# Block 0 of an attention and ternary MLP layer: W_fc's loads, the transposes, the sums of gelu and the order of the projection are rearranged

### What does this kernel compute?

```python
# x: 16 x 2048 x 1024, one head; softmax over an axis of length 1, so the weights are 1
# and attention reduces to the sum of v over the keys, then w_o
values = jnp.einsum('bhqk,bhkd->bhqd', softmax(attn_logits, axis=1), v)
...
# ternary weights: gamma = mean(|W|) + EPS; sign(W/gamma) * min(round(|W/gamma|), 1)
h = jnp.einsum('btd,hd->bth', x, absmean(W_fc))      # 1024 -> 4096
h = jax.nn.gelu(h, approximate=False)
h = layernorm(h, ln_w, ln_b)                         # over the 4096
return jnp.einsum('bth,dh->btd', h, absmean(W_proj)) # 4096 -> 1024
...
x = x + attn(layernorm(x))
x = x + ffn(layernorm(x))
```

### Which lines change?

In the front part w_v is loaded by ScalarE's queue during the token sums, w_o goes to buffers of its own, and 14 of W_fc's 16 pieces wait for nothing. ScalarE scans 27 of W_fc's 32 tiles (12 of them before block 0's normalisation), VectorE 5. Block 0 is transposed by TensorE and copied out of PSUM by ScalarE and VectorE. Statistics of the token sums are taken two groups at a time. In block 0 GpSimd keeps S1 and S2; the W_proj scan is shared half and half and spread over 25 tiles instead of 22. Block 0's proj takes groups 0, 1 and 2 for each weight tile, then the matmuls of the bias rows, then group 3. The epilogue adds its other terms first and the projection last, and the very last group is done in two halves.

```diff
-SCAN0, SCAN1 = 1, 23
+SCAN0, SCAN1 = 1, 26
-def scan_on_dve(t):
-    return t % 4 == 1
-J_GP = 25
-J_QP = 27
+def scan_on_act(t):
+    return t % 2 == 1
+J_GP = 27
+J_QP = 29
+K_V = 11
+K_ABS = 6
...
             for k in range(16):
-                if k >= 8:
-                    sync.wait_ge(v_wa, 2 * (k - 8) + 2)
+                if k >= 14:
+                    sync.wait_ge(v_wa, 2 * (k - 14) + 14)
                 sync.dma_start(out=WF[:, 2 * k:2 * k + 2, :],
...
-            for gr in range(4):
-                transposes(gr)
...
+            for j in range(NJ):                     # gpsimd
+                gpsimd.wait_ge(a_gelu, j + 1)
+                if j == 0:
+                    gpsimd.tensor_copy(out=S1[:], in_=GT[j % 2][:]).then_inc(g_s1, 1)
+                else:
+                    gpsimd.wait_ge(g_s1, j)
+                    gpsimd.tensor_tensor(out=S1[:], in0=S1[:], in1=GT[j % 2][:], op=OP.add).then_inc(g_s1, 1)
+                gpsimd.wait_ge(a_sq, j + 1)
...
+                    gpsimd.tensor_tensor(out=S2[:], in0=S2[:], in1=GSQ[:], op=OP.add).then_inc(g_s2, 1)
...
+            def abs_f(k):                           # scalar
+                scalar.wait_ge(d_wf[k], 16)
+                for j in range(2 * k, 2 * k + 2):
+                    if j % 2 == 0 and k >= K_V:
+                        continue
...
+                    scalar.activation(out=P[n % 2], in_=WF[:, j, :], func=AF.Abs,
+                                      accum_out=pscan[:, j:j + 1]).then_inc(a_scf, 1)
...
+            for k in range(K_ABS):
+                abs_f(k)
+            scalar.wait_ge(v_rc2, 1)
...
+            for k in range(K_ABS, 16):
+                abs_f(k)
...
                     scalar.wait_ge(p_fc, c + 1)
                     if c >= 2:
                         scalar.wait_ge(v_g, c - 1)
+                        if c < 34:
+                            scalar.wait_ge(g_s1, min(c - 1, 32))
                     scalar.activation(out=GT[c % 2][:], in_=F[j % 4], func=AF.Gelu,
...
-                    if c >= 1:
-                        scalar.wait_ge(v_s2, c)
+                    if 1 <= c <= NJ:
+                        scalar.wait_ge(g_s2, c)
...
+                        for c in range(4):          # tensor, block 0's transposes
+                            d = 4 * h + c
+                            last = tensor.matmul(out=F[u % 3][:, 128 * c:128 * c + 128],
+                                                 lhsT=HL(g)[:, sp, 128 * d:128 * d + 128], rhs=ident16[:],
+                                                 start=True, stop=True, skip_group_check=True)
...
+                if b == 0:
+                    O = [P[0], P[1], FB[:, 0:1024]]
+                    tensor.wait_ge(v_tp, 1)
+                    for j in range(NJ):
+                        tensor.wait_ge(v_g, j + 1)
+                        tensor.wait_ge(v_qp, j + 1)
...
+                        for tg in range(3):
+                            for s in range(2):
+                                for hh in range(2):
+                                    last = tensor.matmul(out=O[tg][:, 512 * hh:512 * hh + 512],
+                                                         lhsT=G[:, j, s, 128 * tg:128 * tg + 128],
+                                                         rhs=QP[:, j, 512 * hh:512 * hh + 512],
...
+                    for j in range(NJ):
+                        for hh in range(2):
+                            last = tensor.matmul(out=F[2 + hh][0:6, :], lhsT=LW[:, j, :],
+                                                 rhs=QP[:, j, 512 * hh:512 * hh + 512],
...
+                    halves = [(0,), (1,)] if n == 31 else [(0, 1)]
...
+                    for hh in range(2):             # epilogue of the last group
+                        c = slice(512 * hh, 512 * hh + 512)
+                        vector.wait_ge(p_proj, 32 + hh)
+                        vector.scalar_tensor_tensor(out=xe[:, c], in0=ps[:, c], scalar=r3c[:, tg:tg + 1],
+                                                    in1=xe[:, c], op0=OP.mult, op1=OP.add).then_inc(v_pf, 1)
```

More of the change, by code:

```diff
@@ L133, in build_nc @@
         d_ring = [sem(f"d_ring{k}") for k in range(4)]
-        d_wa = [sem(f"d_wa{k}") for k in range(8)]
+        d_wv = [sem(f"d_wv{k}") for k in range(4)]
+        d_wo = [sem(f"d_wo{k}") for k in range(4)]
         d_wf = [sem(f"d_wf{k}") for k in range(16)]
@@ L188, in _ @@
             for k in range(4):
[L189 to L193, removed]
+                WO, h = (WO0, k) if k < 2 else (WO1, k - 2)
+                sync.dma_start(out=WO[:, 2 * h:2 * h + 2, :],
+                               in_=wog[2 * k:2 * k + 2].rearrange("c p d -> p c d")).then_inc(d_wo[k], 16)
             for k in range(16):
-                if k >= 8:
-                    sync.wait_ge(v_wa, 2 * (k - 8) + 2)
+                if k >= 14:
+                    sync.wait_ge(v_wa, 2 * (k - 14) + 14)
                 sync.dma_start(out=WF[:, 2 * k:2 * k + 2, :],
@@ L204, in transposes, with scanned @@
                                              in_=HL(gr)[:, s, :]).then_inc(d_tr[gr % 2], 16)
-            for gr in range(4):
-                transposes(gr)
+            def scanned(q):
+                sync.wait_ge(a_scp if scan_on_act(q) else v_scp, q // 2 + 1)
             for t in range(32):
@@ L211, in _ @@
                 else:
[L212 to L216, removed]
+                    scanned(t - 4)
                 r = 16 + t
@@ L220, in _ @@
                 if u < 4:
[L221 to L225, removed]
+                    scanned(28 + u)
                 else:
@@ L264, in _ @@
                 gpsimd.dma_start(out=XE[gr][:], in_=xg[gr, :, :]).then_inc(d_xe[gr], 16)
-            for gr in range(32):
-                gpsimd.wait_ge(v_out, gr + 1)
+            for gr in range(31):
+                if gr < 3:
+                    gpsimd.wait_ge(v_rest, gr + 1)
+                else:
+                    gpsimd.wait_ge(v_pf, gr + 1)
                 gpsimd.dma_start(out=og[gr, :, :], in_=XE[gr % 2][:]).then_inc(d_out[gr % 2], 16)
@@ L270, in _ @@
                     gpsimd.dma_start(out=XE[gr % 2][:], in_=xg[gr + 2, :, :]).then_inc(d_xe[gr % 2], 16)
-            for k in range(2):
-                gpsimd.wait_ge(d_out[k], 16 * 16)
+            for hh in range(2):
+                gpsimd.wait_ge(v_pf, 32 + hh)
+                gpsimd.dma_start(out=og[31, :, 512 * hh:512 * hh + 512],
+                                 in_=XE[1][:, 512 * hh:512 * hh + 512]).then_inc(d_out[1], 16)
+            gpsimd.wait_ge(d_out[0], 16 * 16)
+            gpsimd.wait_ge(d_out[1], 16 * 17)
         @block.scalar
@@ L303, in stats @@
                 scalar.activation(out=r3, in_=rc3, func=AF.Sqrt).then_inc(a_r3, 1)
-            scalar.preload_act_table(AF.Sqrt)
[L306 to L318, removed]
+            def abs_f(k):
[3 more added lines that the diff above has]
+                        continue
+                    n = j if k < K_V else K_V + k
+                    if n >= 2:
+                        scalar.wait_ge(a_scf, n - 1)
+                    scalar.activation(out=P[n % 2], in_=WF[:, j, :], func=AF.Abs,
+                                      accum_out=pscan[:, j:j + 1]).then_inc(a_scf, 1)
@@ new lines, in hi_0, with evict_hi @@
+            def hi_0(g):
+                scalar.wait_ge(v_l, g + 1)
+                if g >= 2:
+                    scalar.wait_ge(p_tr, 4 * (g - 2) + 4)
+                scalar.activation(out=HL(g)[:, 0, :], in_=XR[XO.index(g) % 4][:], func=AF.Copy).then_inc(a_hi, 1)
+            def evict_hi(g):
+                for h in range(2):
+                    u = 4 * g + h
+                    scalar.wait_ge(p_tr, u + 1)
+                    scalar.activation(out=LT[:, 0, 4 * h:4 * h + 4, 128 * g:128 * g + 128],
+                                      in_=F[u % 3].rearrange("p (c t) -> p c t", t=128),
+                                      func=AF.Copy).then_inc(a_ev, 1)
@@ new lines, in _ @@
+            scalar.preload_act_table(AF.Sqrt)
+            for q in range(8):
+                k = 2 * (q % 2)
+                scalar.wait_ge(v_rc1, q + 1)
+                scalar.activation(out=r1[:, k:k + 2], in_=rc1[:, k:k + 2], func=AF.Sqrt).then_inc(a_r1, 1)
+                if 2 <= q < 6:
+                    scalar.dma_start(out=WV[:, 2 * (q - 2):2 * (q - 2) + 2, :],
+                                     in_=wvg[2 * (q - 2):2 * (q - 2) + 2].rearrange("c p d -> p c d")
+                                     ).then_inc(d_wv[q - 2], 16)
@@ L319, in _ @@
+            for k in range(K_ABS):
+                abs_f(k)
+            scalar.wait_ge(v_rc2, 1)
+            scalar.activation(out=r2, in_=rc2, func=AF.Sqrt, scale=LSCALE * LSCALE).then_inc(a_r2, 1)
+            hi_0(0)
+            hi_0(1)
+            evict_hi(0)
+            hi_0(2)
+            evict_hi(1)
+            hi_0(3)
+            evict_hi(2)
+            evict_hi(3)
+            for k in range(K_ABS, 16):
```

(188 more changed lines are left out.)

139 lines of the change are left out of this document (77 added, 62 removed).

### Where does the old version spend its time?

How to read it: one execution, slowest core, us unless ns; L and a number is a source line. 1 busy time by engine, 2 the same in 40 slices (tenths; PEclk the granted TensorE clock), 3 DMA queues, 4 the chain that set the end, 5 groups by cost and what they waited for, 6 DMA issues and landing times.

```text
span 2035.1 us, 23614 instructions; the slowest of 8 cores (2022.5 to 2035.1 us)
## 1 busy us (share of the span) xinstructions
PE 1878.5 (92%) x8562; PEld 857.9 (42%) x8562; DVE 1150.8 (57%) x1735; ACT 503.0 (25%) x757; POOL 34.4 (2%) x68
## 2 busy tenths in 40 slices
PE   6109876999999999999999999999999999999997
PEld 3104322344444444444444444444444444444443
DVE  6749984517767677527751577137730776147411
ACT  0047853103312332003310232013310332023200
POOL 0000000000000000000000000000000000000000
PEclk9559988899999999999999999999999999999999
DMA  6973556230035200820041001310041002100010
GB/s 182 337 226 135 184 167 197 47 98 22 1 71 178 83 1 9 229 84 11 1 104 42 21 1 29 96 42 1 1 104 42 21 1 57 37 32 1 1 42 21
DMA packets 101986, 150.52 MB, mean 74 GB/s; under 512 B 71536, under 2 KB 71664, under 8 KB 99824
## 3 DMA queue, kind: packets, MB, share of 16 engines
q1 hardware_dynamic: 92656, 115.46, 19.9%
q0 software_dynamic: 9216, 33.56, 4.7%
HBM read 115.44 MB, written 16.78 MB: 65 GB/s over the span
## 4 chain that ended last, share of the span: by engine, by line
PE 84%; DVE 5%; DVEq 3%; DMA 2%; issue 2%; ACT 1%; SPq 1%; ACTq 0%; POOL 0%; POOLq 0%
PE PB L448 42%; PE FB L426 38%; DVEq L710 2%; DMA XR<-wp 2%; SPq L203 1%; PE FB L396 1%; DVE S L707 1%; PE FB L467 1%; PE FB L460 1%; DVE S L702 1%; DVE QP L553 1%; DVE small L680 1%; ACT GSQ L336 1%; PE FB L382 1%; DVE QF L548 0%
## 5 line engine op out<-in xcount | busy, mean ns | idle before, releaser
L448 PE MATMUL PB<-QP,G 128*128 128x512 fp8e4 x4096 | 902.5, 382 | 25.6 <-DVE QP L553 25.6
L426 PE MATMUL FB<-LT,QF 128*128 128x512 f16 x4096 | 891.3, 380 | 5.4 <-DVE QF L548 5.4
L448 PEld LDWEIGHTS PB<-QP,G 128*128 128x128 f16 x4096 | 401.6, 99 | 522.9 <-issue 53.1
L426 PEld LDWEIGHTS FB<-LT,QF 128*128 128x128 fp8e4 x4096 | 401.6, 98 | 493.3 <-issue 14.4
L331 ACT ACTIVATE GT<-FB 128x512 f32<-128x512 f32 x256 | 152.3, 595 | 957.9 <-PE FB L426 525.9
L585 DVE SCALAR_TENSOR_TENSOR XE<-PB,small,XE 128x1024 f32<-128x1024 f32 x32 | 41.1, 1283 | 428.1 <-PE PB L448 425.9
L702 DVE TENSOR_TENSOR S<-S,GT 128x512 f32<-128x512 f32 x248 | 171.4, 691 | 178.3 <-ACT GT L331 178.3
L711 DVE SCALAR_TENSOR_TENSOR G<-GT,lnw_c,G 128x512 f16<-128x512 f32 x256 | 192.4, 752 | 19.9 <-issue 0.9
L707 DVE TENSOR_TENSOR S<-S,GSQ 128x512 f32<-128x512 f32 x248 | 171.4, 691 | 7.0 <-issue 0.4
L336 ACT ACTIVATE GSQ<-GT 128x512 f32<-128x512 f32 x256 | 161.6, 631 | 46.8 <-DVE S L707 25.3
L708 DVE TENSOR_SCALAR G<-GT,lnw_c 128x512 f16<-128x512 f32 x256 | 122.8, 480 | 0.0
(11 more groups left out here) (107 smaller groups left out, 519.1 us busy)
## 6 DMA issues: line engine op xcount, KB each, us to landing
XR<-wp SPq DMA_DIRECT2D x64, 512.0 KB, 4.9
XR<-x SPq DMA_DIRECT2D x60, 512.0 KB, 5.2
WF<-wf SPq DMA_DIRECT2D x16, 1024.0 KB, 31.8
XE<-x POOLq DMA_DIRECT2D x32, 512.0 KB, 3.8
out<-XE POOLq DMA_DIRECT2D x32, 512.0 KB, 3.0
WA<-wv SPq DMA_DIRECT2D x4, 1024.0 KB, 12.9
WA<-wo SPq DMA_DIRECT2D x4, 1024.0 KB, 21.4
XR<-wv SPq DMA_DIRECT2D x8, 512.0 KB, 7.0
```

Source lines behind the costliest of these rows:

```text
L426: last = tensor.matmul(out=F[j % 4], lhsT=QF[:, j, 128 * d:128 * d + 128], rhs=LT[:, s, d, :], start=(d == 0 and s == 0), stop=(d == 7 and ...
L448: last = tensor.matmul(out=P[tg % 2][:, 512 * hh:512 * hh + 512], lhsT=G[:, j, s, 128 * tg:128 * tg + 128], rhs=QP[:, j, 512 * hh:512 * hh ...
```

### How fast was the old version?

| | before |
|---|---|
| time, median of 3 | 2034.24 us (2034.03 to 2034.37) |
| profiled execution: own time / span of its slowest core | 2036.68 / 2035.1 us |
| PE (TensorE matmul) busy | 1878.5 us, 92% |
| DVE (VectorE) busy | 1150.8 us, 57% |
| ACT (ScalarE) busy | 503.0 us, 25% |
| POOL (GpSimd) busy | 34.4 us, 2% |
| chain that ended last, by engine | PE 84%, DVE 5%, DVEq 3%, DMA 2%, issue 2% |
| granted clock, mean of each core | 0.960 to 0.966 |

### Did it help?

| | before | after |
|---|---|---|
| time, median | 2034.30 us (2034.03 to 2035.68, 4 runs) | 2004.15 us (2002.21 to 2004.88, 4 runs) |
| profiled execution: own time / span of its slowest core | 2036.68 / 2035.1 us (core 3) | 2004.88 / 2003.3 us (core 6) |
| token sums end, mean of the 8 cores | 53.5 us | 70.1 us |
| block 0's fc starts, mean of the 8 cores | 153.2 us | 144.2 us |

What follows compares the result with a forecast made beforehand. With TensorE gapless from block 1 on, only front, block 0 and tail could gain: 17 us in front, 3 in fc, 39 in proj, 3 in tail. Sum 62 saved, 1972 us; predicted 1970, range 1946 to 1998.

Steps and rivals of the forecast that it cites:

- Blocks 1 to 7 do not change: From block 1 on: TensorE has no gap and nothing there changes, so no gain is claimed.
- Block 0's proj gains 39 us: Block 0's proj: 172 us become 133, as three groups per tile give about 86 us of matmuls, hiding W_proj's loads.
- The tail gains 3 us: Tail: it loses two VectorE steps and half of another, 3 us.
- fc gains 3 us: Block 0's fc: two adds per tile leave VectorE; 132.1 us become 129, 3 saved.
- The allowance: Block 0's fc: about 4 us per tile instead of TensorE's 3.45, because GpSimd and VectorE read the same SBUF.
- A rival, 1 in 5: Block 0's fc: GpSimd and VectorE exclude each other, 5.3 us a tile, fc 170 us, whole 2011; chance 1 in 5.
- The front starts fc 17 us earlier: Front: with TensorE transposes and a shorter later scan, fc starts at 137 us instead of 153.7.
- the longer wait of the token sums: Front: token sums wait longer, sharing DMA with w_v; no separate size, counted within the 17 us saved.
- some 18: Front: W_fc tiles remaining for the later scan after 12 of ScalarE's are scanned earlier, about 20 us.
- The sum of the forecast, 62: Whole kernel: front 17, fc 3, proj 39 and tail 3 us saved, giving 1972 us; likeliest 1970.

### Why was the prediction half right?

The change made the kernel faster by 30.1 us; 64 were forecast, and 2004.2 us lies above the range, which ended at 1998. **The main cause of the missing half is that GpSimd's adds stop VectorE while they run**, so that block 0's fc took 151.9 us where the forecast had 129. With the adds left out, all else as changed, the kernel took 1969.8 us instead of 2004.2; with the same adds made on other data, and nothing waiting for them, 1999.3; with the adds back on VectorE 1988.7. The second cause, half as large, is that the token sums in the front ended 17 us later than before.

- *Blocks 1 to 7 do not change.* Right: 1564.5 us in both, from block 1's first to the last matmul.
- *Block 0's proj gains 39 us by taking three groups for each weight tile, which hides the second load of W_proj.* Right: 171.6 us became 130.1, all of it busy TensorE, where the chain before ran through loads of 4.7 to 6.4 us. This is read from the two traces; no run undoes this part alone.
- *The tail gains 3 us.* Right: 13.1 us from the last matmul to the end of the span became 9.4.
- *fc gains 3 us: two adds per tile leave VectorE, and about 4 us per tile are allowed because both engines read the same SBUF.* Wrong, and this is the term that failed: 132.1 us became 151.9, 4.7 per tile. The allowance let GpSimd's adds run for the most part beside VectorE's remaining work. They do not: quantising and the second part of G, which read two SBUF tensors, and the scaling of gelu, which reads one, waited for an add that was running when they started: 1855 ns for 1278 in the mean, 1387 for 751 and 823 for 480. The scan (1206 ns for 1211) and ScalarE's square (630 for 631) were not held up. VectorE stayed the bound, busy for 145 of the 152 us; without the adds it was busy for 95 in this stage, with them on VectorE itself for 130. The Trainium skill (GPSIMD Engine Reference, Specifications) says that GpSimd's SBUF interface is shared with VectorE, with contention for two-input and two-port operations. The trace agrees for the operations with two inputs, and gives the price; whether the scaling is a two-port operation no run shows. By the same page of the Trainium skill, section Elementwise, an add on GpSimd takes about twice VectorE's time; here it was 1.27 us undisturbed against 0.684, 1.9 times, and 1.55 to 1.80 in the mean beside VectorE.
- *A rival, 1 in 5: the two engines exclude each other, 5.3 us per tile, 2011 us.* This is what happened, at 4.7 per tile. That it is less than 5.3 fits three things, which no run takes apart: an undisturbed add took 1.27 us and not twice 0.684, the scan, part of the 5.3, is not held up, and an operation that waits ends its own length less 0.19 us after the add.
- *The front starts fc 17 us earlier: a shorter scan and transposes on TensorE, less the longer wait of the token sums, which share DMA with w_v.* Mis-sized: fc started 9 us earlier in the mean and 6 on the profiled cores. The wait of the sums was given no size of its own; it took 17 us, as the sums ended at 70.1 us instead of 53.5 in the mean of the cores. Behind them 25 were gained: from the sums' end to fc's start 74.2 us instead of 99.7. (Of the 32 tiles of W_fc 20 were left for the later scan, and not some 18.) The prediction named only w_v's loads as the cause of the wait. That was half of it: with w_v moved behind the tokens the sums ended at 64.5 us, with statistics of single groups instead of pairs at 63.4, with both at 54.1, and the kernel took 1999.2, 1996.2 and 1989.8 us. So the pairs alone cost 10 us, w_v alone 9, and both together 16.

The sum of the forecast, 62, less 23 in fc and 11 in the front, plus 2.5 in proj and 0.8 in the tail, is the 31 to 32 us that the spans show. Either of the two misses alone would have left the time inside the range: 1988.7 us with the adds back on VectorE, 1989.8 with the sums' loss undone. The range left out a rival with a chance of 1 in 5, and it had no room for a second miss beside it. A kernel with both repaired was not run.

### What carries over to other kernels?

Moving float32 adds from VectorE to GpSimd does not free VectorE where its remaining work reads two SBUF tensors. Here an add on GpSimd took 0.80 us of VectorE's time by the waits that it caused, an add on VectorE itself 0.56, and the kernel was 15.5 us faster with the adds on VectorE. So count as VectorE's time what an add still has to run when one of VectorE's operations on two tensors starts; a reduction beside the add was not held up. In the token sums a ring of four buffers that is consumed two at a time made VectorE wait for tiles, and so did a load put beside a ring that was only just ahead; whether more buffers would mend it was not run. Taking three groups for each weight tile gave TensorE enough work to hide the load that had paced the first group, worth 41.5 us here.

### What was not expected of the hardware?

The delay is neither a general slowdown nor a fixed price: the operation that starts second waits until the first is done. Over the eight cores of the changed kernel's profiled execution, 136 quantisings that started inside an add all ended 1.08 to 1.09 us after the add's end. For 168 second parts of G it was 0.55 to 0.56 us, and for 90 scalings 0.28 to 0.29, although the add had anything from 0.26 to 1.21 us left when these started. Each figure is the operation's own length (1.27, 0.74 and 0.475 us) less 0.19. So the delay is about 1.0 us where the add has 1.2 us left, which was the common case, and 70 scalings that started in the last 0.08 us of an add lost nothing. In the other direction most adds that started into one of these operations ended 1.12 us after it, against 1.27 us alone; 78 reductions that started inside an add kept their 1.21 us.

The cores of one execution differed in the sums' end by 9 us after the change (64.7 to 73.8), where they had differed by 1.7 before and differed by 1.8 with single groups and w_v behind the tokens.
